# One stream of attention steps with the other layers' work in its slots, and causal first-pass products issued twice

### What is the reference?

```python
x = x + attn_causal(layernorm(x)); x = x + moe0(layernorm(x))      # gelu experts, 8, top 2
x = x + attn_decay(layernorm(x));  x = x + moe0(layernorm(x))      # scores * decay_mask[|q-k|], no causal mask
x = x + attn_sparse(layernorm(x)); x = x + moe1(layernorm(x))      # 68 offsets, bias by offset, gated output
x = x + attn_rope(layernorm(x));   x = x + moe1(layernorm(x))      # causal; silu experts and a shared expert
# each attention: softmax(q k^T / sqrt(8) ...) v, then an output projection
# each moe: every expert over all tokens, weighted by router probabilities of the top 2
```

### Which lines change?

The blocks between prologue and end become one block, `main`, with 64 attention steps in a row. All other work (projection, output projection, routing, experts) is cut into slots, by batch; every engine goes through the same slots, a set number of them behind each score tile, in the windows of steps given below. So batch 0 is in its expert layer while other batches are in attention. The projection of batch 0 stands ahead of the first step, and the last batch's last layers behind the last one.

With it go: TensorE's banks are divided anew (a ring of three for first-pass parts and slot work, three for second-pass scores, one each for attention output and slot output; before, the non-causal layers had four score and three first-pass banks); causal first-pass parts hold one head, and each such product is issued twice into the same bank; the far scores of the decay layer are one fp32 product of 17 rows instead of a bf16 one of 97, and their bf16 splits fall away; gelu, silu and the gate are made from Tanh and Square; token weights are multiplied into the experts' hidden values by GpSimd, and the experts' sums stay in a bank until one addition; `x - mean` is scaled by a power on GpSimd.

The core of the diff (the scheduling of slots is shown for TensorE; the other engines have the same loops):

```diff
+            SINGLE = [(b, g) for b in range(B) for g in range(G)]
+            PAIRED = [(2 * p + i, g) for p in range(B // 2) for g in range(G) for i in range(2)]
+            STEPS = [(l, b, g) for l in range(LAYERS)
+                     for b, g in (SINGLE if attentions[l]["kind"] == "causal" else PAIRED)]
...
+            FIN, ROU = 21, 28
...
+            def phase_costs(phase, l):
+                if phase == "finish":
+                    return [0.6] * FIN
+                if phase == "route":
+                    return [0.6] * ROU
+                if phase == "experts":
+                    return [0.9 if ffns[l]["shared"] else 1.5] * (8 * ups(l) + 12)
+                return [0.8] * (3 + 2 * chunk_slots(l))
...
+            JOBS = [[("project", 0, b)] for b in range(B)]
+            for l in range(LAYERS):
+                for b in range(B):
+                    JOBS.append([("finish", l, b), ("route", l, b), ("experts", l, b)]
+                                + [("project", l + 1, b)] * (l + 1 < LAYERS))
...
+            WINDOWS = [None, (0, 1.3), (1.3, 2.6), (2.6, 4), (4, 8), (8, 12), (12, 16), (16, 20),
+                       (23, 27), (27, 31), (31, 35), (35, 39), (39, 43), (43, 47), (47, 50), (50, 53),
+                       (53, 56.5), (56.5, 60), (60, 64), None]
...
+                a, z = (K0[int(s)] + int((s - int(s)) * (K0[int(s) + 1] - K0[int(s)])) if s < N else K0[N] for s in window)
+                for i in range(len(costs)):
+                    advance[a + int((z - a) * sum(costs[:i]) / sum(costs))] += 1
+                ends[job[-1]] = z
+            HEAD = sum(len(phase_costs(phase, l)) for phase, l, b in JOBS[0])
...
+                RING, S_BANKS, O_BANK, Y_BANK = (0, 1, 2), (3, 4, 5), 6, 7
+                NS = len(S_BANKS)
...
-                    def first_scores(b, it, some):
...
+                    def first_scores(n, some):
+                        p = PLAN[n]
+                        for s in some:
+                            hd, i, m, width = p.parts[s]
+                            pe.wait_ge(*ring_free())
+                            dst = ring_tile(("max", n, s), m_taken(M0[n] + s + 1), taken_time(n, s))
+                            for i_again in range(2 if p.causal else 1):
+                                ins = nc.tensor.matmul(dst[:, 0:width], QA[n % 3][rows_of(hd), hd % 2, i * P:(i + 1) * P],
+                                                       KA[n % 3][rows_of(hd), hd % 2, m * CH:m * CH + width], start=True, stop=True)
+                            if p.causal and P * (i + 1) <= CH * (m + 1):
+                                ins = nc.tensor.matmul(dst[:, width - P:width], ident_b[:], tri[:], start=False, stop=True,
+                                                       skip_group_check=True)
                             ins.then_inc(m_scores.sem, 1)
 
...
+                    def second_scores(n, u, x):
+                        p = PLAN[n]
+                        I, j, q0 = p.units[u]
+                        hd = HEADS[x]
+                        dst = score_bank(n, u, x)[:, 0:CH - q0]
+                        by_pe = p.adds and hd == GH - 1
+                        if p.far[u]:
+                            fb = FULL0[n] % 2
+                            K, Q = KF[fb][32 * hd:32 * hd + 2 * HD + 1, :], QF[fb][32 * hd:32 * hd + 2 * HD + 1, :]
...
+                    LAG = 2
+                    for n in range(N):
+                        l, b, g = STEPS[n]
+                        p = PLAN[n]
+                        more = n + 1 < N
+                        now[0] = 2 * K0[n] - 0.5
+                        if more:
+                            pe.wait_ge(*ready[(n + 1) % 3]((n + 1) // 3 * (16 * NLOAD) + 16 * NLOAD))
+                            first_scores(n + 1, range(PRE))
+                            issued = PRE
...
+                        for k, (u, x) in enumerate(units):
+                            now[0] = 2 * (K0[n] + k)
+                            if p.full and k == 0:
+                                pe.wait_ge(*n_stored(16 * R0[n + 1]))
+                                fn = FULL0[n]
+                                pe.wait_ge(*far_ready[fn % 2]((fn // 2 + 1) * (16 * 2 * GH)))
+                            if k + early < len(units):
+                                second_scores(n, *units[k + early])
+                            if more:
+                                first_scores(n + 1, range(issued, taken_by(n, k)))
+                                issued = ahead(n, k, max(issued, taken_by(n, k)))
+                            if p.full and not p.far[u]:
+                                lower_scores(n, u, x)
+                            if x == GH - 1:
+                                if u > 0:
+                                    values(n, u - 1)
+                                if more and u == p.UM:
+                                    turn_maxima(n + 1)
+                            now[0] += 1
+                            for i in range(advance[K0[n] + k]):
+                                next(slots)
+                        values(n, p.U - 1)
+                    now[0] = 2 * K0[N]
+                    for i in slots:
+                        pass
...
+                            if s % 4 == 0 and 1 <= q <= 2 * NU and not shared:
+
+                                act.wait_ge(*ex_poly(up - polys_skipped(l)))
+                                nc.scalar.activation(poly[(q - 1) % 2], poly[(q - 1) % 2], ACT.Tanh, scale=GELU_C).then_inc(ex_tanh.sem, 1)
+                            if s % 4 == 0 and q < 2 * NU:
+                                src = bank[ring_bank["up", l, b, q]]
+                                act.wait_ge(*up_made(up + 1))
+                                act.wait_ge(*ex_gated(max(0, up - 1)))
+                                if not shared:
+                                    act.wait_ge(*half_made(l + 1))
+                                    nc.scalar.activation(xh[q % 2], src, ACT.Identity, bias=b_half[:, q % NU:q % NU + 1], scale=0.5)
+                                    nc.scalar.activation(poly[q % 2], src, ACT.Square, bias=b_half[:, q % NU:q % NU + 1],
+                                                         scale=0.5).then_inc(up_taken.sem, 1)
+                                elif q % NU == NU - 1:
+                                    nc.scalar.activation(xh[q % 2], src, ACT.Copy).then_inc(up_taken.sem, 1)
+                                else:
+                                    nc.scalar.activation(xh[q % 2], src, ACT.Copy, scale=0.5)
+                                    nc.scalar.activation(poly[q % 2], src, ACT.Tanh, scale=0.5).then_inc(up_taken.sem, 1)
+                            yield
...
+                        def gate(q):
+                            c, e = divmod(q, NU)
+                            up = Q0[l] + 2 * NU * b + q
+                            item = I0[l] + 2 * NI * b + c * NI + min(e, NI - 1)
+                            if e == NU - 1 and shared:
+                                pool.wait_ge(*up_taken(up + 1))
+                                pool.wait_ge(*ex_gated(up))
+                                nc.gpsimd.tensor_tensor(h[item % 2], h[item % 2], xh[q % 2], ALU.mult).then_inc(ex_gated.sem, 1)
...
+                            else:
+                                pool.wait_ge(*ex_tanh(up + 1 - polys_skipped(l)))
+                            pool.wait_ge(*down_made(max(0, item - 1)))
+                            nc.gpsimd.tensor_scalar(poly[q % 2], poly[q % 2], 1.0, None, ALU.add).then_inc(ex_raised.sem, 1)
+                            raised[0] += 1
+                            pool.wait_ge(*ex_raised(raised[0]))
+                            nc.gpsimd.tensor_tensor(h[item % 2], poly[q % 2], xh[q % 2], ALU.mult).then_inc(ex_gated.sem, 1)
+
+                        def weigh(q):
+                            c, e = divmod(q, NU)
+                            up = Q0[l] + 2 * NU * b + q
+                            item = I0[l] + 2 * NI * b + c * NI + min(e, NI - 1)
+                            if shared and e == E:
+                                return
+                            pool.wait_ge(*ex_gated(up + 1))
+                            pool.wait_ge(*wb_in[item % 3]((item // 3 + 1) * 16))
+                            nc.gpsimd.tensor_tensor(h[item % 2], h[item % 2], Wb[item % 3], ALU.mult).then_inc(ex_weighted.sem, 1)
+
...
```

More of the change, by code:

```diff
@@ L23 @@
 from contextlib import ExitStack
+import math
 fp32 = mybir.dt.float32
@@ L334, in scalar_statistics @@
[L334 to L349, removed]
@@ new lines, in main @@
+                wT = stretch(9 * CH, T, rows=E + 1)
+                whole = [stretch(CH * i, CH) for i in range(2)]
+                rest = [stretch(2 * CH + CH * i, CH) for i in range(2)]
+                factor = stretch(4 * CH, 4 * CH).rearrange("p (k t) -> p k t", k=4)
+                gate_out = stretch(4 * CH, CH)
+                far_full = [stretch(8 * CH + CH * i, CH) for i in range(2)]
```

(79 more changed lines are left out.)

2070 lines of the change are left out of this document (1075 added, 995 removed).

### What did one profiled run look like?

One profiled execution on the slowest core, in us unless ns is written; L12 is line 12 of the kernel. 1 busy time (PEld: TensorE's weight loads), 2 busy tenths in 40 slices (PEclk: granted clock), 3 DMA queues, 4 the chain that ended last, 5 costly groups with the idle time before them and its releaser, 6 DMA issues. The chain is left out here.

```text
span 4779.2 us, 64062 instructions
## 1 busy us (share of the span) xinstructions
PE 3598.3 (75%) x19485; PEld 1216.0 (25%) x19533; DVE 3136.1 (66%) x7977; ACT 2076.1 (43%) x4223; POOL 267.7 (6%) x346
## 2 busy tenths in 40 slices
PE   2588885923788988898868658888877747888767
PEld 1222222611111111111116412222215521222155
DVE  5566663555687778777835568888875546666454
ACT  2366663332244444444533424444442214666522
POOL 0011111011000000000000000000000011111100
PEclk9688885965588688878858868888887877888779
DMA  2211102945022111212020121111110021111010
GB/s 55 63 37 29 37 13 52 248 109 151 31 61 55 47 37 50 59 26 55 17 51 0 36 81 37 48 48 29 40 31 25 20 58 46 29 37 29 20 36 18
DMA packets 125692, 233.28 MB, mean 49 GB/s; under 512 B 27766, under 2 KB 78518, under 8 KB 122078
## 3 DMA queue, kind: packets, MB, share of 16 engines
q1 hardware_dynamic: 125424, 229.99, 18.3%
HBM read 168.79 MB, written 82.99 MB: 53 GB/s over the span
## 5 line engine op out<-in xcount | busy, mean ns | idle before, releaser
L986 ACT ACTIVATE Ex<-bank 128x512 f32<-128x512 f32 (+3 forms) x3328 | 1574.8, 525 | 1364.0 <-PE bank L904 648.0
L1015 DVE CUSTOM_DVE_ANT_0 waste<-bank,tab_m 128x512 bf16<-128x512 f32 (+3 forms) x1792 | 1054.6, 627 | 192.1 <-PE bank L846 151.5
L1009 DVE TENSOR_REDUCE mx<-bank 128x2 f32<-128x1024 f32 (+3 forms) x768 | 712.7, 956 | 386.1 <-PE bank L857 269.8
L874 PE MATMUL bank<-Ex,Vt 128*9 128x512 f32 (+3 forms) x6656 | 922.8, 633 | 14.3 <-ACT Ex L986 14.1
L1050 DVE TENSOR_TENSOR bank<-bank,tab_e 128x512 f32<-128x512 f32 (+1 forms) x1088 | 648.0, 623 | 285.6 <-PE bank L889 266.8
L846 PE MATMUL bank<-KA,QA 48*128 48x512 bf16 (+3 forms) x1792 | 672.3, 429 | 196.5 <-DVE mx L1015 124.5
L889 PE MATMUL bank<-QA,KA 49*128 49x512 bf16 (+4 forms) x2816 | 684.6, 392 | 145.7 <-ACT Ex L986 116.4
L1447 DVE SCALAR_TENSOR_TENSOR x_sb<-bank,weight,x_sb 128x128 f32 x1088 | 307.4, 344 | 273.4 <-PE bank L1363 271.6
L889 PEld LDWEIGHTS bank<-QA,KA 49*128 49x128 bf16 (+1 forms) x2816 | 171.8, 97 | 824.4 <-ACT Ex L986 635.8
L853 PE MATMUL bank<-KA,QA 48*128 48x512 bf16 (+3 forms) x1536 | 292.2, 383 | 118.3 <-DVE mx L1009 63.8
L356 PE MATMUL bank<-ident,xn 128*128 128x128 f32 x288 | 75.8, 415 | 353.5 <-DVE xn L344 347.7
(11 more groups left out here) (149 smaller groups left out, 2272.3 us busy)
## 6 DMA issues: line engine op xcount, KB each, us to landing
q_d<-split SPq DMA_DIRECT2D x128, 96.0 KB, 1.8
k_d<-split SPq DMA_DIRECT2D x128, 96.0 KB, 1.9
QA<-q_d SPq DMA_DIRECT2D x128, 96.0 KB
KA<-k_d SPq DMA_DIRECT2D x128, 96.0 KB
Vt<-V_sb SPq DMA_DIRECT2D x64, 144.0 KB
ol_d<-Ov SPq DMA_DIRECT2D x512, 18.0 KB
QA<-q_d SPq DMA_DIRECT2D x128, 64.0 KB
KA<-k_d SPq DMA_DIRECT2D x128, 64.0 KB
```

The source lines that it names most:

```text
L874: ins = nc.tensor.matmul(bank[O_BANK][32 * h:32 * h + VW, q0:CH], Vt[b][:, j, h * VW:(h + 1) * VW], Ex[:, u % 2, h, 0:CH - q0], start=firs ...
L986: nc.scalar.activation(Ex[:, u % 2, h, 0:CH - q0], score_bank(it, u, x)[:, 0:CH - q0], ACT.Exp).then_inc(exped.sem, 1)
L1009: nc.vector.tensor_reduce(mx[:, h::2, i, m], psum[:, base:base + 2, 0:width], AX.X, ALU.max).then_inc(m_taken.sem, 1)
L1015: nc.vector.tensor_tensor_reduce(out=waste[:, n % 2, 0:width], in0=bank[base][:, 0:width], in1=tab_m[g % 2][:, h, c0:c0 + width], scale=1. ...
```

### How long did it take before?

| | us |
|---|---|
| time, median of 3 runs | 4784.58 (4744.7 to 4834.88) |
| the profiled execution, its own time | 4781.32 |
| its span in the trace | 4779.2 |
| TensorE (PE) matmul busy | 3598.3 (75%) |
| VectorE (DVE) busy | 3136.1 (66%) |
| ScalarE (ACT) busy | 2076.1 (43%) |
| GpSimd (POOL) busy | 267.7 (6%) |
| mean granted TensorE clock | 0.796 of full |

### What did the forecast say?

TensorE was taken to bound the kernel: 2620 + 918 + 292 + 269 = 4099 us of work, 3609 us at a clock of 0.92, 3880 us with 7% gaps, 4120 us with the ends; range 3820 to 4480 us.

### Did it help?

The kernel now needs 59.5% more time.

The changed kernel takes 7607.92 us (median of 4 runs, 7595.9 to 7619.96) against 4780.62 us before: a ratio of 1.595, with a 95% interval of 1.586 to 1.605. It is slower by 2827 us. The profiled execution has a span of 7596.2 us at a mean granted TensorE clock of 0.632.

A forecast was written before the change was run, and what follows sets the result against it.

The forecast's parts named there:

- sum for the stream: TensorE work during the attention steps: 2620 + 918 + 292 + 269 = 4099 us, at a clock of about 0.81.
- Far products: Decay layer: 512 products at 460 ns in bf16 become fp32 ones at 985 ns, about 269 us more TensorE work.
- The second issue: Causal layers: first-pass products, busy for 292 us, are issued twice, adding 292 us of TensorE work.
- A clock of 0.92 through denser work: Attention steps: denser TensorE work is granted 0.92 instead of about 0.81, making 4099 us of work 3609 us.
- Gaps of 7%: Attention steps: idle gaps from in-order waits between slots and attention stretch 3609 us to 3880 us.
- The pairs of the causal first pass: Causal layers: the prediction doubled the first pass's 292 us and had no term for issuing heads singly.
- The ends: Work left ahead of the first and behind the last attention stage: 240 us, with 60 us of TensorE work.
- The strongest case to the other side: Attention steps: clock stays 0.81, gaps 14%, so 5006 us, slower; chance of slower by over 2% was 0.05.

### Why was the prediction wrong?

The prediction was 4120 us, faster; the kernel takes 7608 us, slower by 59%. Its view of the mechanism held in the main: the work outside attention moved into the attention steps (1716 us outside became 424 us) and TensorE became the engine that sets the end, with VectorE well below it (3023 us busy, 40%). What failed are the quantities of its sum for the stream, and most of all the clock. The sum was 4099 us of TensorE work at a clock of 0.81, which is 3320 us at full clock, run at a clock of 0.92 with 93% of the time busy: 3880 us. In the trace the stream has 5930 us of busy time at a clock of 0.62, about 3677 us at full clock, and TensorE was busy for 83% of it: 7172 us. So the work is 1.11 times the forecast, the clock makes 1.48 and the waits 1.12. Single changes show where the loss comes from: products issued ahead of their slot (777 us), the fp32 far products (749 us) and the second issue (187 us).

- **Far products, forecast as 269 us more: mis-sized.** The step took 985 ns as the price of an fp32 product of 512 columns and multiplied it by 512. But each fp32 product leaves two records: the row that it read counts 32 for 16 products (two for each of eight chunks). After, they are 1024 records of 1101 ns, 1011 us against 235 us, 776 us more. With the far scores made as one bf16 product of 49 rows, which leaves out the decay factors, the kernel took 6859 us, so the fp32 product costs 749 us. The Trainium skill, "FP8 and Floating Point Precision" (TensorE Precision Notes), has true fp32 in four passes through the array. The 2.07 us that one far product takes at 1.2 GHz in the trace, for 512 columns, come near that: the bf16 product of 512 columns beside it takes 0.60 us, so the ratio is about 3.5.
- **The second issue, forecast as 292 us more: about right for the copy.** In the second causal layer, half of the causal work, the copy adds 134 us of busy time (shown below). It cost less time than that: with every causal product issued once the kernel took 7421 us, 187 us less.
- **A clock of 0.92 through denser work: the step that failed most.** TensorE was busy for 80% of the span instead of 75%, and the clock fell. In three decay steps without other work TensorE was 87% busy at a clock of 0.50. With the far products run over 128 rows instead of 17, so that each sums four heads, it was 0.75, and the kernel took 6982 us instead of 7608. In the layer whose waits were longest, the sparse one, the clock rose from 0.62 to 0.76 when its waits were taken away (next point). So waits, and the rows of fp32 products, moved the clock in these runs; that denser work raises it by itself none of them shows. The kernel before held decay steps with the same products that were 92% busy at a clock of 0.59 and 87% busy at 0.90. Nor are rows the whole cause: with the far products made as bf16 products of 49 rows the clock of these three steps stayed at 0.52, and causal products over 112 rows left the clock of their layer at 0.66 (0.67 without that change). What holds it down in the decay layer stays open.
- **Gaps of 7%: 17% of the stream (1242 of 7172 us), and 32% of the sparse layer.** A wait that the prediction had only in general terms: TensorE issues first-pass products early into a bank that VectorE frees within the same slot, and the next score stands behind it in order. With the early issue taken away the kernel took 6831 us, 777 us less, 608 of them in the sparse layer, and the clock there rose from 0.62 to 0.76 as the waits went.
- **The pairs of the causal first pass: their loss was put at nothing.** Before, the causal layers issued the scores of two heads in pairs on the two halves of the array's rows. After, one head's product is issued, twice, on the same half. The timelines show what that means, for one pair of 384 columns before and one doubled product of 384 columns after, both at a granted clock of 1.00:

```profile
449.18 0.34 PE L853 MATMUL bank<-KA,QA 48*128 48x384 bf16 x2
```

```profile
355.48 0.50 PE L694 MATMUL bank<-KA,QA 48*128 48x384 bf16 x2
```

  Two heads' scores took 0.34 us; one head's, issued twice, 0.50 us. The first-pass products of the second causal layer (busy time of TensorE and of its weight loads, clock, DMA), in the kernel before, then in the stream with one issue, then with two:

```profile
3975.00:4525.00 550.00, 133.62 (x716) 36.39 (x716) 0.84 0.10 26
```

```profile
6236.00:7282.00 1046.00, 251.80 (x716) 64.91 (x715) 0.78 0.18 49
```

```profile
6324.00:7458.00 1134.00, 385.42 (x1434) 97.07 (x1434) 0.78 0.17 46
```

  The busy time of 292 us that the forecast doubled was that of pairs. Single products take 252 us here instead of 134, at a clock of 0.78 instead of 0.84, and the second copy comes on top. The page before could have told it: 1536 products of 383 ns are 588 us, twice the busy time.
- **The ends, forecast as 240 us: 424 us.** Part of it is a stall at the start: the spreading of the tables (copies of the decay and bias tables by DMA) now stands in ScalarE's queue ahead of the first projection. From 86 to 204 us the trace shows nothing but its DMA issues there, at 212 GB/s over the 150 us around them, and TensorE waits for 126 us.

The strongest case to the other side, 5006 us, named the right direction, a clock that does not rise and waits between slots and attention. It stopped short because it kept the clock at 0.81 and the work at the forecast size.

With early issue, the fp32 product and the second issue all taken back (with causal second-pass scores in pairs as well, and the decay factors of the far scores left out) the kernel took 5876 us, so 1732 of the 2847 us against the 4760 us before beside these runs are accounted for. Of the remaining 1116 us the runs show the place of a large part: a decay step without other work still takes 119 us against 76.6 us on average before, and 42 us x 16 = 680 us is an estimate if every step loses as much. The clock is the smaller part of these 42 us. A step before that ran at the same clock of 0.59, with as many products, took 92 us with TensorE idle for 8 us; now TensorE is idle for 28 us. For 18 us of them it waits until ScalarE's exponential frees one of the three score banks. A fourth bank (before, there were four) took these waits away, but waits for VectorE came in their place, and the step still took 111 us; moving the subtraction of the maximum ahead of the next score did not help (122 us). What orders these steps without such waits, and what holds their clock near 0.6, is not settled.

### What carries over to other kernels?

Before work is moved behind an engine, write that engine's time as work over clock and busy share, and check all three: a product's records against its count (an fp32 product left two here), pairs on two halves of the array against single ones, and the clock of the products in question. In a shared in-order queue, a product that is issued early should ask for a bank that was freed in an earlier slot; one freed in the same slot made two engines take turns here. Do not expect a busy engine to keep its clock, or repeated products to raise it: measure it. And before a loss is put down to the clock, look for a step of the kernel before that ran at the same clock.

### What was not expected of the hardware?

- The granted clock of the decay steps depended on the rows that fp32 products fill: 0.50 with far products of 17 rows and 0.75 with the same 965 products over 128 rows, while TensorE was busy for 87% and 80% of the stretch.
- Steps with the same products ran at very different clocks in one execution: decay steps of the kernel before took 92 us at 0.59 and 71 us at 0.90, with TensorE busy for 92% and 87% of them.
- Repeating a product of 48 rows did not raise the clock: in the first causal layer it was 0.67 with two issues and with one. With the first copy over 112 rows it was 0.66, and TensorE was busy for 1308 us instead of 1115 us for as many products.
- A stretch's clock rose from 0.62 to 0.76 when waits between TensorE and VectorE were taken away, with its products unchanged. There a wait cost twice, since it also cost clock.
